# Reworking the first normalisation, the routing block and the last addition of a four-layer image network

### What is the reference?

```python
h = _layernorm(seq, ln_g, ln_b) + pos          # pos = sinusoids * pos_scale
xz = h @ in_proj_w.T                           # ... selective scan follows
```

```python
logits = x @ gate_w + gate_b
probs = softmax(logits); idx = argmax(probs); prb = probs[idx]
pos = (cumsum(one_hot, axis=0) * one_hot).sum(-1) - 1
kept = pos < C
buf = zeros((E, C, D)).at[idx, pos_safe].set(x, mode='drop')
```

### What was edited?

Front block: `load_constants` and `norm_image` go. `mamba_input` loads x in four parts of three tiles, the mean matrix behind the first, and runs one pipeline over all twelve tiles in one block: variance by the 384-column matmul, Ln and Exp on ACT, two DVE instructions per tile that multiply by gain and `rstd`, and the addition of `pos` per tile, one half on DVE and the other on POOL. `pos` is scaled by ACT in the middle of the pipeline (at s = 3). `ddiag` is built by ACT.

Routing: the same Ln and Exp in place of root, reciprocal and spread. Transposition and scores become one matmul of 136 columns (`turn_w`: identity and gate weights side by side); ACT copies both parts; the scores are added in SBUF. The batches are (3, 3, 3, 2, 1) tiles.

Experts: SP waits for the rows of expert 0 before it issues those of expert 1. Combine: PE only transposes, with a ring of four pairs of PSUM banks, and DVE adds to the state.

```diff
@@ mamba_input
+                load_x(0)
+                sp.dma_start(k.mean_w[:], A["c_mean"]).then_inc(mean_in, 16)
                 sp.dma_start(gb[:], A["l0_ln"]).then_inc(pos_in, 16)
                 sp.dma_start(pscale[:], ...).then_inc(pos_in, 16)
+                load_x(1)
+                sp.dma_start(pos[:], A["c_pos"]).then_inc(pos_in, 16)
+                load_x(2)
+                load_x(3)
...
+                for s in range(NV + 4):            # pool
+                    if s < NV:
+                        ...
+                        pool.tensor_tensor(xs[:, s % DEEP, :], tile(s)[:, 0, :], tile(s)[:, 1, :], ALU.add)
+                    if 2 <= s <= NV + 1:
+                        ...
+                        pool.tensor_tensor(sq[:, v % DEEP, 0, :], sq[:, v % DEEP, 0, :], sq[:, v % DEEP, 1, :], ALU.add)
+                    if s >= 4:
+                        v = s - 4
+                        pool.wait_ge(scaled, v + 1)
+                        if v == 0:
+                            pool.wait_ge(pos_done, KC)
+                        n = tile(v)[:, 1, :]
+                        pool.tensor_tensor(n, n, pos[:, 1, v % NT * T:(v % NT + 1) * T], ALU.add)
...
+                        act.activation(rstd[:, v % DEEP, :], k.PS[:, DEEP + v % DEEP, :T], ACT.Ln, bias=k.eps5[:])
+                        act.drain()
+                        act.activation(rstd[:, v % DEEP, :], rstd[:, v % DEEP, :], ACT.Exp, scale=-0.5)
+                    if s == 3:
+                        act.wait_ge(pos_in, 48)
+                        for c in range(KC):
+                            act.activation(pos[:, c, :], pos[:, c, :], ACT.Identity, bias=gb[:, c, 1:2], scale=pscale[:])
...
+                        for c in range(KC):        # vector
+                            n = tile(v)[:, c, :]
+                            op = dve.scalar_tensor_tensor(n, n, gb[:, c, 0:1], rstd[:, v % DEEP, :], ALU.mult, ALU.mult)
+                    if s >= 3:
+                        v = s - 3
+                        ...
+                        n = tile(v)[:, 0, :]
+                        dve.tensor_tensor(n, n, pos[:, 0, v % NT * T:(v % NT + 1) * T], ALU.add)
@@ route_images
-    QV = 3
+    BATCH = (3, 3, 3, 2, 1)
+    SCATTER = BATCH[0] + 6
-                        for t in range(TT):
-                            mm = pe.matmul(k.PS[:, 2 + v % 2, t:t + 1], sq[:, v % DEEP, 0, t * P:(t + 1) * P],
-                                           k.mean_w[:, 0:1], start=True, stop=True)
+                        pe.matmul(k.PS[:, 2 + v % 2, :T], k.mean_w[:], sq[:, v % DEEP, 0, :], start=True, stop=True)
...
-                                mm = pe.transpose(k.PS[:, 4 + n % 2, i * P:(i + 1) * P], k.N[:, i, at:at + P], k.ident[:])
+                                mm = pe.matmul(k.PS[:, 4 + n % 2, i * WIDE:(i + 1) * WIDE], k.N[:, i, at:at + P],
+                                               turn_w[:, i, :], start=True, stop=True)
-                        for t in range(TT):
-                            at, lg = (v % NT) * T + t * P, (r * TT + t) * NE
-                            for i in range(KC):
-                                mm = pe.matmul(k.PS[:, 6 + q % 2, lg:lg + NE], k.N[:, i, at:at + P], gate_w[:, i, :], ...)
-                        for t in range(TT):
-                            mm = pe.matmul(k.PS[:, 2 + v % 2, P + t * P:2 * P + t * P],
-                                           rstd[:, v % DEEP, t:t + 1].broadcast_to([P, P]), k.ident[:], ...)
@@ experts
             rows(0)
+            sp.wait_ge(rows_in[0], 16)
             rows(1)
@@ combine
-                    for i in range(KC):
-                        pe.matmul(k.PS[:, 2 * (n % 2) + i, :GN], k.ident[:], k.X[:, i, n * GN:(n + 1) * GN], start=True,
-                                  stop=False)
...
-                            mm = pe.matmul(k.PS[:, 2 * (n % 2) + i, t * P:(t + 1) * P], YG[:, n % DEEP, t, i * P:(i + 1) * P],
-                                           k.ident[:], start=False, stop=(t == GT - 1))
+                            mm = pe.transpose(k.PS[:, 2 * (n % RING) + i, t * P:(t + 1) * P],
+                                              YG[:, n % DEEP, t, i * P:(i + 1) * P], k.ident[:])
-                    act.activation(k.X[:, :, n * GN:(n + 1) * GN], k.PS[:, 2 * (n % 2):2 * (n % 2) + KC, :GN], ACT.Copy)
+                    x = k.X[:, :, n * GN:(n + 1) * GN]
+                    dve.tensor_tensor(x, x, k.PS[:, 2 * (n % RING):2 * (n % RING) + KC, :GN], ALU.add)
```

More of the change, by code:

```diff
@@ L65 @@
     pass
[L68 to L83, removed]
@@ new lines, in _ @@
+            @block.tensor
+            def _(pe):
+                pe.wait_ge(mean_in, 16)
+                for s in range(NV + 1):
+                    if s < NV:
+                        pe.wait_ge(x_summed, s + 1)
+                        if s >= DEEP:
+                            pe.wait_ge(centered, s - DEEP + 1)
+                        pe.matmul(k.PS[:, s % DEEP, :T], k.mean_w[:], xs[:, s % DEEP, :], start=True, stop=True)\
+                          .then_inc(mean_ready, 1)
+                    if s >= 1:
+                        v = s - 1
+                        pe.wait_ge(sq_summed, v + 1)
+                        if v >= DEEP:
+                            pe.wait_ge(logged, v - DEEP + 1)
+                        pe.matmul(k.PS[:, DEEP + v % DEEP, :T], k.mean_w[:], sq[:, v % DEEP, 0, :], start=True, stop=True)\
+                          .then_inc(var_ready, 1)
@@ L275, in _ @@
             @block.scalar
             def _(act):
[L277 to L280, removed]
+                act.preload_act_table_set("natural_log_exp_and_others")
+                act.wait_ge(eps_set, 1)
+                for s in range(NV + 1):
+                    if s < NV:
+                        act.wait_ge(centered, s + 1)
+                        if s >= DEEP:
+                            act.wait_ge(var_ready, s - DEEP + 1)
+                        act.activation(sq[:, s % DEEP, :, :], tile(s), ACT.Square).then_inc(squared, 1)
+                    if s >= 1:
+                        v = s - 1
+                        act.wait_ge(var_ready, v + 1)
+                        if v >= DEEP:
+                            act.wait_ge(scaled, v - DEEP + 1)
+                        act.activation(rstd[:, v % DEEP, :], k.PS[:, DEEP + v % DEEP, :T], ACT.Ln, bias=k.eps5[:])\
+                           .then_inc(logged, 1)
+                        act.drain()
+                        act.activation(rstd[:, v % DEEP, :], rstd[:, v % DEEP, :], ACT.Exp, scale=-0.5).then_inc(inverted, 1)
+                    if s == 3:
+                        act.wait_ge(pos_in, 48)
+                        for c in range(KC):
+                            act.activation(pos[:, c, :], pos[:, c, :], ACT.Identity, bias=gb[:, c, 1:2], scale=pscale[:])\
+                               .then_inc(pos_done, 1)
@@ L281, in _ @@
                 act.wait_ge(params, 160)
+                act.wait_ge(const_in, 32)
+                for d in range(2):
+                    for j in range(JD):
+                        act.activation(w.ddiag[:, d, j, :], k.ident[:], ACT.Copy, scale=w.vec[:, d, j, 1:2])
                 act.mul(w.ncb[:], w.vec[:, :, :, 0], -1.0)
@@ L3195, in route_images, with last, width, slots @@
     NV = NB * NT
-    QV = 3
-    QT_ = QV * TT
-    NQ = NV // QV
+    BATCH = (3, 3, 3, 2, 1)
+    NQ = len(BATCH)
+    QT_ = max(BATCH) * TT
+    WIDE = P + NE
+    SCATTER = BATCH[0] + 6
+    def last(q):
+        return sum(BATCH[:q + 1]) - 1
+    def width(q):
+        return BATCH[q] * TT
+    def slots(q):
+        return slice((last(q) + 1 - BATCH[q]) * TT, (last(q) + 1) * TT)
+    def batch_at(s, lag):
+        return [q for q in range(NQ) if last(q) + lag == s]
     with ExitStack() as ctx:
@@ L3248, in scatter @@
                 def scatter(t):
-                    if t % QT_ == 0:
-                        pool.wait_ge(slot_done, t // QT_ + 1)
-                        pool.wait_ge(t_done, t + QT_)
-                        if t == 0:
-                            pool.wait_ge(k.buf_clear, 16 * (ZN + ZY))
+                    for q in range(NQ):
+                        if t == slots(q).start:
+                            pool.wait_ge(slot_done, q + 1)
+                            pool.wait_ge(t_done, slots(q).stop)
+                    if t == 0:
+                        pool.wait_ge(k.buf_clear, 16 * (ZN + ZY))
                     pool.indirect_dma_start(
@@ L3351, in _ @@
                         if v >= DEEP:
-                            act.wait_ge(spread, v - DEEP + 1)
-                        act.activation(rstd[:, v % DEEP, :], k.PS[:, 2 + v % 2, 0:TT], ACT.Sqrt, bias=k.eps5[:])\
-                           .then_inc(rooted, 1)
+                            act.wait_ge(normalized, v - DEEP + 1)
+                        act.activation(rstd[:, v % DEEP, :], k.PS[:, 2 + v % 2, :T], ACT.Ln, bias=k.eps5[:]).then_inc(logged, 1)
+                        act.drain()
```

(10 more changed lines are left out.)

357 lines of the change are left out of this document (151 added, 206 removed).

### Where does the old version spend its time?

How to read it: one execution, slowest core, us unless ns; L and a number is a source line. 1 busy time by engine, 2 the same in 40 slices (tenths; PEclk the granted TensorE clock), 3 DMA queues, 4 the chain that set the end, 5 groups by cost and what they waited for, 6 DMA issues and landing times. The chain is left out here.

```text
span 5473.4 us, 50928 instructions
## 1 busy us (share of the span) xinstructions
PE 4687.1 (86%) x14598; PEld 2576.3 (47%) x14599; DVE 3435.9 (63%) x5112; ACT 2153.0 (39%) x3497; POOL 2324.6 (42%) x2114
## 2 busy tenths in 40 slices
PE   5787788988778888699899899596999899996898
PEld 3333333433333333255455555374555555555576
DVE  2899999999999999859479365374232101003232
ACT  2665666656566666332232222211222222122232
POOL 3888898888888888502101200371000000003111
PEclk8999999999999999899999999798999999995899
DMA  2534434443344444200100100210112000000222
GB/s 83 156 115 140 139 119 129 134 132 114 117 152 128 129 128 129 79 31 0 56 31 0 47 4 1 64 17 15 59 44 90 3 0 2 0 20 26 64 73 94
DMA packets 222219, 391.87 MB, mean 72 GB/s; under 512 B 35987, under 2 KB 205753, under 8 KB 217117
## 3 DMA queue, kind: packets, MB, share of 16 engines
q1 hardware_dynamic: 213852, 383.83, 22.1%
q0 software_dynamic: 8128, 5.27, 0.6%
HBM read 337.13 MB, written 58.23 MB: 72 GB/s over the span
## 5 line engine op out<-in xcount | busy, mean ns | idle before, releaser
L934 POOL TENSOR_TENSOR DBU<-DU,BB 128x461 f32<-128x461 f32 (+1 forms) x1280 | 1372.6, 1087 | 298.6 <-DVE PS L978 286.2
L624 PE MATMUL PS<-G,ident 128*128 128x461 f32 (+1 forms) x2560 | 1151.5, 577 | 371.8 <-DVE G L989 369.1
L978 DVE TENSOR_TENSOR_SCAN PS<-PS,HC,DBU 128x461 f32<-128x461 f32 (+1 forms) x1024 | 1151.1, 1170 | 5.5 <-ACT PS L796 5.3
L796 ACT ACTIVATE PS<-DT,alog 128x461 f32<-128x461 f32 (+1 forms) x1280 | 825.3, 645 | 720.6 <-DVE PS L978 719.7
L624 PEld LDWEIGHTS PS<-G,ident 128*128 128x128 f32 x2560 | 458.0, 192 | 1028.9 <-DVE G L989 800.9
L989 DVE TENSOR_TENSOR G<-PS,CB 128x461 f32<-128x461 f32 (+1 forms) x1280 | 788.0, 627 | 7.8 <-PE PS L624 7.8
L3051 DVE TENSOR_TENSOR X<-X,PS 128x768 f32 x12 | 11.5, 954 | 555.1 <-PE PS L3018 555.1
L3007 PE MATMUL PS<-QT,N 128*128 x864 | 311.9, 488 | 4.9 <-SPq L57 2.5
L1367 POOL TENSOR_TENSOR X<-X,FF x12 | 40.4, 3370 | 639.3 <-ACT EV L1362 639.3
L3018 PE MATMUL PS<-AT,XT 128*128 128x384 f32 x864 | 310.4, 486 | 0.0
L978 DVE TENSOR_TENSOR_SCAN PS<-PS,DBU 128x461 f32<-128x461 f32 (+1 forms) x256 | 271.8, 1107 | 58.7 <-POOL DBU L934 56.6
(11 more groups left out here) (438 smaller groups left out, 7379.7 us busy)
## 6 DMA issues: line engine op xcount, KB each, us to landing
BB<-proj_dram SPq DMA_DIRECT2D x256, 461.0 KB, 4.1
CB<-proj_dram SPq DMA_DIRECT2D x64, 922.0 KB, 6.0
BB<-proj_dram SPq DMA_DIRECT2D x64, 460.0 KB, 4.7
ew<-in_l_w SPq DMA_DIRECT2D x16, 1024.0 KB, 6.7
CB<-proj_dram SPq DMA_DIRECT2D x16, 920.0 KB, 5.9
w_fc<-in_l_w_fc SPq DMA_DIRECT2D x4, 2048.0 KB, 11.7
XI<-xi_dram SPq DMA_DIRECT2D x8, 928.0 KB, 4.9
xi_dram<-XI SPq DMA_DIRECT2D x8, 922.0 KB, 6.6
```

The lines of the kernel that those rows point to most:

```text
L624: pe.matmul(PS[:, j, :wide(g)], k.ident[:], G[:, S % 4, :wide(g)], start=False, stop=(n == DS - 1))\
L796: act.activation(DA(S), DT[:, j, :wide(g)], ACT.Exp, scale=w.alog[:, chunk(g)[1], j, n:n + 1]).then_inc(da_done, 1)
L934: pool.tensor_tensor(DBU[:, S % 4, :wide(g)], DU[:, j, :wide(g)], BB[:, 2 * u + n % 2, :wide(g)], ALU.mult).then_inc(dbu_done, 1)
L978: dve.tensor_tensor_scan(flow(HS(S), g), flow(DA(S), g), flow(DBU[:, S % 4, :wide(g)], g), start, ALU.mult, ALU.add).then_inc(h_done, 1)
```

### How long did it take before?

| | us |
|---|---|
| median of 3 runs | 5524.17 (5510.80 to 5525.89) |
| profiled execution, its time | 5475.16 |
| profiled execution, span | 5473.4 |
| mean granted PE clock | 0.950 of full speed |

### What did the forecast say?

The prediction took wait chains to bound front and routing, PE to bind combine with DMA near behind. Gains 28 + 45 + 1 + 8.5 = 82.5; 5524.2 - 82.5 = 5442 us, range 5408 to 5482.

### Did it help?

The edit saved 1.5% of the run time.

The changed kernel took 5433.02 us, median of four executions (5419.09 to 5449.95), against 5520.69 us (5510.80 to 5525.89) for the kernel before on the same chip: a ratio of 0.9845 with a 95% interval of 0.9813 to 0.9877. The gain is 87.7 us (68 to 103 by the interval); 82.5 was forecast, with a time of 5442.

What follows compares the result with a forecast made beforehand.

Steps and rivals of the forecast that it cites:

- Front, 28 forecast: Front block before the scan: the scan starts at 69 us instead of 96.70, 28 us gained.
- the scaling at 21.5 to 26.0: Front: ACT scales `pos` inside the pipeline from near 21.5 us; POOL and DVE were let stop until 26.0.
- 41.5 from 26.0: Front: POOL's 26.9 us and DVE's 14.6 added without overlap, so both end near 67.5.
- Rival 1: Front: POOL and DVE overlap after all, 10 us more gained, 5432 in all; chance 0.15.
- Routing, 45 forecast: Routing, first add to last scatter: 115 us against 160.5, first scatter at +50 instead of +70.6; 45 gained.
- The two waits of 7.8 and 5.5: Routing: after the first scatter POOL waits twice more, batches 1 and 2; batches 3 and 4 are ready.
- Rival 2: Routing keeps long POOL waits: 20 us less gained, 5462; routing bound 135 with first scatter at +52; chance 0.18.
- Rows, 1 forecast: Expert 0's rows, loaded without expert 1's beside them: up to 2.5 us saved, 1 taken.
- Combination, 8.5 forecast: Combine: transfers bind at 360 GB/s, 26.2 us and 2 to land, end at 5464 against 5473.4; 8.5 gained.
- Rival 3: Experts: PE enters and stays at its lower clock level, costing up to 335 us; chance 0.05.
- The 49 us: Whole kernel: timed runs before lay 49 us above their profile; the forecast carried that along, 5392.7 becoming 5442.
- The prediction's own sign of being wrong: Whole kernel: among its signs of being wrong, stages that the diff does not touch move by more than 10 us.

### Why was the prediction right?

**Front, 28 forecast, 29.8 measured.** The first add at 7.0 (6.2), the scaling at 21.5 to 26.0 (21.61 to 26.10) and its stop came as written. POOL and DVE block each other: 2.71 against 1.14, and taking one SBUF operand away gave 5.3 us back. Adding their work in full, 41.5 from 26.0, was 2.4 too much: DVE's last instruction ended 39.1 after the scaling. One term was too small: two multiplications take 1.14 with POOL idle (53.82), not 0.88, which for ten pairs would make the sum 44 (an estimate). So some 5 us of the work did overlap, and the two errors partly cancel; that the front came out within 2 us is in part luck. Rival 1, full overlap with a scan start near 58, is refuted for this kernel; with the operand in PSUM the period was the 3.2 that it assumed, but the scan started at 61.6. The Trainium skill (SBUF — State Buffer, section "SBUF: two separate sides") says that whoever of the two starts first keeps the shared ports for its whole instruction. The trace agrees that one of them waits: 2.71 for DVE beside a POOL add of 0.99. Who wins, its start times do not show: DVE's record begins 0.03 us before POOL's at 45.89, where DVE waits, and also at 56.22, where POOL does (1.43).

**Routing, 45 forecast, 48.1 measured.** Two terms were mis-sized. The tile was taken at 6.0 because PE's clock had been 0.50; it was 0.98 from 4966 to 4990 and the tile took 4.72 (POOL's square sums at 4970.67, 4975.39 and 4980.11), so the first scatter came at +44 instead of +50. The two waits of 7.8 and 5.5 came as 8.4 and 5.3, but a third, 2.9, was called absent: batch 4 is not ready when POOL reaches it, since its chain ran 13.7 us beside scatters. One step more of distance in POOL's list removed most of the first two waits, which shows the coupling that the prediction named. Rival 2 put half of 61.9 us of waits behind the first scatter, but 23.7 of these lie before it, in a time that its +52 already holds. Behind the first scatter POOL waited 38.2 before and waits 16.6 now: near half, as the rival has it, but its 135 would have been 123 by that count (an estimate), and 112.5 was measured, against 115 forecast.

**Rows, 1 forecast, nothing to be told from zero** (5.8 to 6.6 us to the first turn without the wait, 5.7 to 6.2 with it). **Combination, 8.5 forecast, 9.4 measured,** with DMA as the bound: 316 GB/s over the stretch and the last four groups every 2.65 us, where 360 GB/s was taken for 26.2 us and a tail.

**Clock.** Rival 3 did not come: experts at 0.99.

**The 49 us.** The prediction carried the difference between profile and timed executions of the kernel before along. That was the right choice, but it had no reason for it, so this part of the time is luck. It lies, as far as profiles can show, in the edge stage: 353 and 357 in both profiles of the kernel before, 379 and 411 in the changed one. Without that stage the kernel before takes 5121.8 and 5117.4, the changed one 5038.7 and 5039.5, 80.5 apart in the mean; the stretches of the change make 86 of it, less what the long stretches differ by themselves (the scan stage took 2957 to 2963 in these four). What stays open: whether a new front makes that stage longer. The four profiles with the old front show 353 to 374, the ten with the new one 379 to 411. The timed executions do not show such a loss (87.7 and 90.7 us gained), but the front alone gained only 16 of 29 there. An estimate: each timed median, less all other stretches of the same kernel's profile, leaves 374 to 401 us for the stage with the old front and 385 to 402 with the new. By it no step of that size is there in timed executions, and it is the kernel before whose two profiles were short. The prediction's own sign of being wrong, an untouched stage moving by more than 10 us, did occur, in the profiles.

### What carries over to other kernels?

When a profiled execution lies away from the timed ones, first lay the stretches of both side by side, and weigh a change by its own stretch. Where POOL and DVE work on the same tiles, give DVE's second operand to PSUM, and look at each wait in an in-order list for what stands behind it: the same small instructions cost 16 us in one step and saved some 5 one step earlier. Keep long runs of indirect DMAs from running beside a chain of small instructions that the end waits for.

### What was not expected of the hardware?

Beside POOL's indirect DMAs, instructions of DVE that wait for nothing came up to 2.8 us apart (5.2 with four batches): 15.5 and 21.6 us for chains that take 8.0 and 7.6 without scatters. In every kernel with the new routing and scatters beside these chains, the gaps followed one another only after ten to fourteen scatters in a row; a chain beside the first six kept its 8.0. PE shows the same picture in the edge stage, 36-column matmuls 1.4 to 2.8 us apart while gathers run, but not in every execution; that the gathers are its cause was not tried. And PE's granted clock was 0.98, the level of 2.4 GHz, in a stretch of the routing in which it was busy 13.9 of 24 us, where the longer stretch of before had 0.50, that of 1.2 GHz, with 76.5 of 146.
